# Attention in one core: roots and scaling one step up, gate projection ahead of the output product, decayed keys by doubling on ScalarE

**Profiler page.** How to read it: one execution, slowest core, us unless ns; L and a number is a source line. 1 busy time by engine, 2 the same in 40 slices (tenths; PEclk the granted TensorE clock), 3 DMA queues, 4 the chain that set the end, 5 groups by cost and what they waited for, 6 DMA issues and landing times. The chain is left out here.

```text
span 1677.9 us, 26310 instructions
## 1 busy us (share of the span) xinstructions
PE 1301.5 (78%) x9481; PEld 1020.8 (61%) x9481; DVE 1058.8 (63%) x2370; ACT 618.3 (37%) x1187; POOL 447.6 (27%) x300
## 2 busy tenths in 40 slices
PE   4638888889788869976677759986847988867876
PEld 3525766667577647752677757874736877753443
DVE  3827778778876743446777785577165669754443
ACT  2455445455545224422777713212110010013432
POOL 0015414423441400000000027888722213400010
PEclk9968999899989879998555558978878999988998
DMA  3000000000000001113100012334451000000101
GB/s 131 0 14 1 2 1 0 0 0 0 0 0 0 1 14 32 38 42 94 10 0 0 0 36 51 69 49 117 100 125 63 0 1 0 0 0 13 32 25 32
DMA packets 59994, 45.84 MB, mean 27 GB/s; under 512 B 13512, under 2 KB 54427, under 8 KB 58907
## 3 DMA queue, kind: packets, MB, share of 16 engines
q1 hardware_dynamic: 48644, 36.33, 7.1%
q0 software_dynamic: 11264, 8.66, 3.8%
q10 hardware_dynamic: 22, 0.01, 0.0%
HBM read 27.94 MB, written 17.04 MB: 27 GB/s over the span
## 5 line engine op out<-in xcount | busy, mean ns | idle before, releaser
L1541 POOL DMA_INDIRECT ex_sel<-rows,moe_lists x64 | 75.9, 1185 | 448.3 <-DVE moe_lists L1576 429.1
L1326 PE MATMUL banks<-moe_W,all_LM 128*128 (+1 forms) x512 | 117.5, 424 | 40.7 <-DVE all_LM L1426 40.7
L1326 PEld LDWEIGHTS banks<-moe_W,all_LM 128*128 128x128 f32 x512 | 111.6, 330 | 43.3 <-issue 39.8
L2369 PE MATMUL banks<-sc_YF,sc_inv 128*128 128x256 f32 x448 | 104.6, 398 | 23.8 <-POOL sc_YF L2407 23.8
L1468 POOL DMA_INDIRECT acc<-moe_y,moe_lists x64 | 107.8, 1685 | 31.2 <-issue 18.6
L2369 PEld LDWEIGHTS banks<-sc_YF,sc_inv 128*128 128x128 f32 x448 | 89.7, 201 | 38.7 <-issue 17.9
L984 DVE TENSOR_TENSOR at_pm<-banks,at_see 128x768 f32<-128x768 f32 x64 | 58.3, 952 | 74.5 <-PE banks L802 74.5
L2397 ACT COPY all_HX<-banks 128x512 f32<-128x512 f32 x32 | 18.8, 586 | 221.6 <-PE banks L2369 150.9
L802 PE MATMUL banks<-at_qc,at_kc 32*128 32x128 f32 x1280 | 79.1, 308 | 12.3 <-ACT at_pm L635 7.5
L635 ACT COPY at_pm<-banks 32x128 f32<-32x128 f32 (+1 forms) x192 | 56.5, 294 | 79.5 <-PE banks L802 77.7
L802 PEld LDWEIGHTS banks<-at_qc,at_kc 32*128 32x128 f32 x1280 | 64.2, 200 | 33.6 <-ACT at_pm L635 10.3
(11 more groups left out here) (512 smaller groups left out, 3235.8 us busy)
## 6 DMA issues: line engine op xcount, KB each, us to landing
tok_tok<-in_x SPq DMA_DIRECT2D x4, 1024.0 KB, 7.8
acc<-all_HX SPq DMA_DIRECT2D x16, 256.0 KB, 2.3
rows<-rl_xn SPq DMA_DIRECT2D x16, 256.0 KB, 2.4
ex_W<-in_L_ffn_W SPq DMA_DIRECT2D x16, 256.0 KB
out<-ff_yo SPq DMA_DIRECT2D x16, 256.0 KB, 2.2
all_LM<-in_c_fwd SPq DMA_DIRECT2D x1, 2816.0 KB, 11.9
sc_inv<-in_c_inv SPq DMA_DIRECT2D x1, 2816.0 KB, 9.7
ex_sel<-rows,moe_lists POOLq DMA_INDIRECT x64, 2.8
```

The source lines that it names most:

```text
L1326: ins = nc.tensor.matmul(ps[u][:, q, :], R[u][:, P * q:P * q + P], W2[:, i * 4 + u, :, :].rearrange("p a b -> p (a b)"), start=True, stop= ...
L1541: nc.gpsimd.indirect_dma_start(sel[e % 2][:, c, :], None, rows, bass.IndirectOffsetOnAxis(ap=lists[:, e, c:c + 1], axis=0)).then_inc(s_gat ...
L2369: ins = nc.tensor.matmul(pz[j % 4][:, W_ * h:W_ * h + W_], inv[:, at[c, h] + mat, :], YF[:, c, src, :], start=(n == 0), stop=(n == 2 * len ...
```

**Starting point.**

| what | before |
|---|---|
| median of three runs | 1681.05 us |
| the profiled execution's own time | 1679.75 us |
| its span | 1677.9 us |
| TensorE busy | 1301.5 us (78%) |
| VectorE busy | 1058.8 us (63%) |
| ScalarE busy | 618.3 us (37%) |
| GpSimd busy | 447.6 us (27%) |
| mean granted TensorE clock | 0.852 |
| first exponential of the queries, first to last row | 128.6 to 539.5 us |

**Computes.**

```python
q = jnp.exp(rmsnorm(xq @ Wq.T, rms_scale))
k = jnp.exp(rmsnorm(xk @ Wk.T, rms_scale))
v = xv_ @ Wv.T
g = jax.nn.sigmoid(xg @ Wg.T)
lam = jnp.exp(-jnp.exp(time_decay)).reshape(Hh, Dd)
def step(carry, inp):
    A, z = carry
    qt, kt, vt = inp
    A = lam[None, :, :, None] * A + kt[..., None] * vt[..., None, :]
    z = lam[None] * z + kt
    St = jnp.einsum('bhi,bhij->bhj', qt, A)
    Zt = jnp.einsum('bhi,bhi->bh', qt, z)
    return ((A, z), (St, Zt))
att = g * (S / Zs[..., None]).reshape(Bx, Tx, Cx) @ Wo.T
x = x + att
```

**Patch.** The keys decayed to the end of each level's block are no longer five products of GpSimd. GpSimd multiplies the keys once by decays inside blocks of 4; ScalarE then alternates, level by level from 4 up to 64, a copy of the left halves into `kc` and a scaling of the same halves by `lam` to the power of the level, which leaves the decays for the next level in `dk`, and at last those for the block of 128. The eight normalisations of the next row's tokens are woven between these steps, and all of it stands ahead of ScalarE's copies of the values. The queries' decays start at 1 in place of 0. TensorE takes the gate projection ahead of the previous row's output product. In the core the root, the broadcast and the scaling of the queries come one step earlier, the scaling of the keys too.

```diff
         PS = k["banks"]
         two_banks = lambda b, n=2 * HALF: PS[:, b:b + 2, :].rearrange("p a b -> p (a b)")[:, 0:n]
         S = {n: m.sem(n) for n in (
-            "in lam ready shift xn res turned hs diff mix proj projc xvc ss ssv root rms rb qn exp "
-            "v vT g vc01 vc23 vc4 kt u Zs rzb nearp nearc vsb vTsb gsb vcsb ktsb qk kend kc qc qin near1 near23 um state rz rg "
+            "in lam knear actK ready shift xn res turned hs diff mix proj projc xvc ss ssv root rms rb qn exp "
+            "v vT g vc01 vc23 vc4 kt u Zs rzb nearp nearc vsb vTsb gsb vcsb ktsb qk kend qc qin near1 near23 um state rz rg "
             "scoreA scoreB maskA maskB maskC av att wo x2 dveM dveO dveC dveF").split()}
         left = lambda t, h: t.rearrange("p (n s c) -> p n s c", s=2, c=h)[:, :, 0, :]
         right = lambda t, h: t.rearrange("p (n s c) -> p n s c", s=2, c=h)[:, :, 1, :]
@@ -538,15 +538,11 @@
 
                 def operands(b, first):
                     pool.wait_ge(S["exp"], 2 * b + 2)
-                    TT(tiles(dk[:, :]), tiles(kk[:, :]), rpw[:, 1:P + 1].unsqueeze(1).broadcast_to([P, TILES, P]),
-                       ALU.mult).then_inc(S["kend"], 1)
+                    TT(blocks(dk[:, :]), blocks(kk[:, :]), rpw[:, P + 1 - NEAR:P + 1].unsqueeze(1).broadcast_to([P, SEQ // NEAR, NEAR]),
+                       ALU.mult).then_inc(S["knear"], 1)
                     TT(near[0], q[:, :], kk[:, :], ALU.mult).then_inc(S["qk"], 1)
                     if not first:
                         pool.wait_ge(S["scoreB"], KS * b)
-                    for l, h in enumerate(LEVELS):
-                        ins = TT(kc[:, l, :].rearrange("p (n c) -> p n c", c=h), left(kk[:, :], h),
-                                 rpw[:, P - h:P].unsqueeze(1).broadcast_to([P, SEQ // (2 * h), h]), ALU.mult)
-                    ins.then_inc(S["kc"], 1)
                     TT(tiles(qin[:, :]), tiles(q[:, :]), pw[:, 1:P + 1].unsqueeze(1).broadcast_to([P, TILES, P]), ALU.mult).then_inc(S["qin"], 1)
 
                 nc.gpsimd.memset(half[:, :], 0.5).then_inc(S["ready"], 1)
@@ -561,13 +557,11 @@
 
             @block.scalar
             def _(act):
-                def new_tokens(b, first):
-                    if not first:
-                        act.wait_ge(S["turned"], 2 * b)
-                    for t in range(TILES):
-                        n = b * TILES + t
-                        ins = nc.scalar.activation(xn[:, t, :], H[:, n, :], ACT.Identity, bias=shift2[:, bass.ds(n, 1)], scale=rstd2[:, bass.ds(n, 1)])
-                    ins.then_inc(S["xn"], 1)
+                def new_token(b, t):
+                    n = b * TILES + t
+                    ins = nc.scalar.activation(xn[:, t, :], H[:, n, :], ACT.Identity, bias=shift2[:, bass.ds(n, 1)], scale=rstd2[:, bass.ds(n, 1)])
+                    if t == TILES - 1:
+                        ins.then_inc(S["xn"], 1)
 
                 def residual(b):
                     for t in range(TILES):
@@ -602,13 +596,35 @@
                     act.wait_ge(S["qn"], 4 * b + 2 * j + 2)
                     nc.scalar.activation(a[:, :], a[:, :], ACT.Exp, scale=k["rms"]).then_inc(S["exp"], 1)
 
+                def decayed(b, last):
+
+
+                    per = 2 * NL - 1
+                    for i in range(2 * NL):
+                        l = NL - 1 - i // 2
+                        h = LEVELS[l]
+                        kept = kc[:, l, :].rearrange("p (n c) -> p n c", c=h)
+                        if i:
+                            act.wait_ge(S["actK"], per * b + i)
+                        if i % 2 == 0:
+                            ins = nc.scalar.copy(kept, left(dk[:, :], h))
+                        else:
+                            ins = nc.scalar.activation(left(dk[:, :], h), kept, ACT.Copy, scale=pw[:, h:h + 1])
+                        ins.then_inc(S["actK" if i < per else "kend"], 1)
+                        if not last and i < TILES:
+                            new_token(b + 1, i)
+
                 def operands(b, first, last):
+                    act.wait_ge(S["knear"], b + 1)
+                    if not first:
+                        act.wait_ge(S["scoreB"], KS * b)
+                    if not last:
+                        act.wait_ge(S["turned"], 2 * b + 2)
+                    decayed(b, last)
                     act.wait_ge(S["v"], b + 1)
                     nc.scalar.copy(flat(v), two_banks(2)).then_inc(S["vsb"], 1)
                     act.wait_ge(S["vT"], b + 1)
                     nc.scalar.copy(vT[:, :], two_banks(6)).then_inc(S["vTsb"], 1)
-                    if not last:
-                        new_tokens(b + 1, False)
                     if not first:
                         act.wait_ge(S["att"], b)
                     act.wait_ge(S["g"], b + 1)
@@ -644,8 +660,8 @@
                                 keep_left(b + 1)
                             if k_ == 3:
                                 residual(b + 1)
-                            if k_ in (5, 6):
-                                exponential(b + 1, k_ - 5)
+                            if k_ in (4, 6):
+                                exponential(b + 1, k_ // 2 - 2)
 
                 act.wait_ge(S["lam"], 1)
                 nc.scalar.activation(lnl[:, 1:2], lnl[:, 0:1], ACT.Exp).then_inc(S["lam"], 1)
@@ -654,7 +670,8 @@
                 nc.scalar.activation(pw[:, :], up[:, :], ACT.Exp, scale=lnl[:, 0:1])
                 nc.scalar.activation(rpw[:, :], down[:, :], ACT.Exp, scale=lnl[:, 0:1]).then_inc(S["lam"], 1)
                 act.wait_ge(S["shift"], 1)
-                new_tokens(0, True)
+                for t in range(TILES):
+                    new_token(0, t)
                 keep_turned(0)
                 residual(0)
                 keep_proj(0, 1, True)
@@ -732,11 +749,11 @@
                     for name, b0, Wn, x_ in (("vT", 6, "Wv", 2), ("g", 0, "Wg", 3)):
                         if name == "vT":
                             pe.wait_ge(S["qn"], 4 * b + 4)
-                        elif not first:
-                            gather_out(b - 1)
                         for j in range(2):
                             ins = mm(PS[:, b0 + j, :], k[Wn][:, :], xm[x_][:, HALF * j:HALF * j + HALF], start=True, stop=True)
                         ins.then_inc(S[name], 1)
+                    if not first:
+                        gather_out(b - 1)
                     pe.wait_ge(S["xvc"], b + 1)
                     for name, b0, lo, hi, free in (("vc01", 2, 0, 2, "vsb"), ("vc23", 6, 2, 4, "vTsb"), ("vc4", 0, 4, 5, "gsb")):
                         pe.wait_ge(S[free], b + 1)
@@ -815,7 +832,7 @@
                     ins.then_inc(S["av"], 1)
 
                 def core(b, first, last):
-                    pe.wait_ge(S["kc"], b + 1)
+                    pe.wait_ge(S["kend"], b + 1)
                     pe.wait_ge(S["qc"], b + 1)
                     for k_ in range(KS):
                         if k_ % 2:
@@ -839,6 +856,8 @@
                             for n in range(k_, k_ + 4):
                                 mm(PS[:, 4 + n // 4, P * (n % 4):P * (n % 4) + P], state[:, n, :], qin[:, P * n:P * n + P],
                                    start=(n % 4 == 0), stop=False, skip_group_check=True)
+                        if k_ == 4 and not last:
+                            roots(b + 1, 0, False)
                         if k_:
                             values(k_ - 1)
                         if k_ == 0:
@@ -848,8 +867,8 @@
                             squares(b + 1)
                         if k_ == 2:
                             spread_sums(b, last)
-                        if k_ in (4, 5) and not last:
-                            roots(b + 1, k_ - 4, False)
+                        if k_ == 5 and not last:
+                            roots(b + 1, 1, False)
                     pe.wait_ge(S["maskA"], KS // 2 * (b + 1))
                     pe.wait_ge(S["maskB"], KS // 2 * (b + 1))
                     values(KS - 1)
@@ -932,7 +951,7 @@
                     pair(3).then_inc(S["near23"], 1)
                     for l, h in enumerate(LEVELS):
                         ins = TT(qc[:, l, :].rearrange("p (n c) -> p n c", c=h), right(q[:, :], h),
-                                 pw[:, 0:h].unsqueeze(1).broadcast_to([P, SEQ // (2 * h), h]), ALU.mult)
+                                 pw[:, 1:h + 1].unsqueeze(1).broadcast_to([P, SEQ // (2 * h), h]), ALU.mult)
                     ins.then_inc(S["qc"], 1)
                     dve.wait_ge(S["nearp"], 3 * b + 1)
                     dve.wait_ge(S["vTsb"], b + 1)
@@ -995,11 +1014,11 @@
                             if not first:
                                 out_stats(b - 1)
                         if k_ == 3:
+                            if not last:
+                                root_mean(stm, b + 1)
                             gate(b)
-                        if k_ == 4 and not last:
-                            root_mean(stm, b + 1)
```

(4 more changed lines are left out.)

**Forecast.** Two chains were taken to set a batch row's length: the core's query scaling and the operands stage, which becomes bound by ScalarE and TensorE. 1681 less 18 less 12 gave some 1651 us, shaded to 1653, between 1637 and 1673.

**Effect.** Change in run time: -1.6%.

The changed kernel takes 1652.43 us (median of four runs, 1651.04 to 1654.75) against 1681.37 us before (four runs as well, 1673.48 to 1681.97): a ratio of 0.9839, 95% interval 0.9812 to 0.9866, so 1.3 to 1.9% faster. The profiled execution took 1654.75 us, its span is 1653.0 us against 1677.9 us.

What follows compares the result with a forecast made beforehand.

Steps and rivals of the forecast that it cites:

- 18 us for the core: Core: scaling the next row's queries one step earlier saves about 2.6 us a row for seven rows.
- 12 us for the operands stages: Operands stage: bound by ScalarE and TensorE, it keeps about 1.5 us of VectorE's gain over eight rows.
- The stall in the core: Core: TensorE's 2.20 us wait for scaled queries before the keys' broadcast goes, with some semaphore time; about 2.6 us a row.
- VectorE's relief and ScalarE's load: Operands stage: VectorE 4 to 6 us shorter; ScalarE's ten operations, 6.2 us, put its value copy about 9 us after the exponential.
- the 1.5 us: Operands stage: the part of VectorE's gain expected to remain per row, over eight rows.
- The gate order: TensorE, operands stage: gate projection ahead of the output product, expected to hide under the stage's other changes.
- The way to the other side: ScalarE's steps over 1 us each, value copy 5 us later still: eight rows lose 40 us, near 1700; slower by over 0.5%: 0.07.

Runs made afterwards that it cites:

- the doubling alone: Kernel before with only the key decays moved to ScalarE, token operations woven in, and the queries' decays belonging to it; core and gate order as before: 1671.86 us, ratio 0.9961.
- the gate order alone: Kernel before with only the gate projection put ahead of the output product on TensorE: 1677.94 us, ratio 1.0007.

**Why the prediction was right, and which term was not.**

The predicted 1653 us and the measured 1652.43 us agree, but the two terms behind them, 18 us for the core and 12 us for the operands stages, did not come out so: in the traces they are 23.8 us and nothing. That the sum still came out to a microsecond is luck. The main cause of the 29 us is the move of root, broadcast, scaling and the queries' exponential one step up in the core: with that part alone on the kernel before, the time is 1655.95 us, 22.7 us under the 1678.67 us of before by the medians (ratio 0.9884, 0.9844 to 0.9925, so 12.6 to 26.2 us), and the seven stages from the next row's mixing to its keys' exponential fall from 232.0 to 210.5 us; in the full change they are 208.2 us.

**The stall in the core.** The prediction said that TensorE's 2.20 us wait for the scaled queries and some semaphore time would go, 2.6 us a row. That mechanism was right. The wait of 2.20 to 2.21 us stands in all 21 core stages of the three kernels without the move (before, the doubling alone, the gate order alone) and in none of the 35 of the five kernels with it. Eight of the 21 met no stretch at the half clock; they took 32.1 us each. In the kernel after, all seven take 29.7 to 29.9 us: 2.4 us less. Seven times 2.4 is 16.9 us, next to the 18 forecast. The other 7 us of the 23.8 us that the traces show are in the six rows before that ran above 32.14 us, and there the clock had fallen. These are windows of six microseconds in a slowed and in the undisturbed core stage before, the column behind the five engines being the granted clock:

```profile
360.00:366.00 6.00, 4.10 (x48) 3.21 (x48) 3.15 (x5) 2.28 (x5) 0.00 (x0) 0.72 0.00 0
419.00:425.00 6.00, 3.19 (x66) 2.36 (x64) 4.07 (x6) 2.39 (x5) 0.00 (x0) 1.00 0.00 0
```

and the same place of the kernel after:

```profile
348.00:354.00 6.00, 6.00 (x123) 4.95 (x121) 4.30 (x6) 2.63 (x7) 0.00 (x0) 1.00 0.00 0
```

TensorE was busy 3.19 us of six at the full clock, with the stall in it, and 6.00 us after. Within the first window the granted clock is 0.50, 1.2 GHz, from 362.1 to 365.5, right behind the 2.2 us (359.6 to 361.8) in which TensorE had waited. The page "TensorE: Matmul & The Clock Gate" of the Trainium skill, section "Part 1: The HAM clock gate", says that the throttled state is the default and activity releases it; the trace agrees in that only the two levels occur and that the clock fell behind TensorE's waits, but the same wait at 419.6 was left at 1.00, so the waits alone did not decide. In the kernel after, the half clock of these rows came in the operands stages instead; two of them, where it came 15 us into the stage, took 27.09 us where the others took 25.46. Over all eight traces 13 of the 21 core stages with the wait met the half clock and 5 of the 35 without it. That the removed wait caused the better clock in the core is therefore likely and not shown: no run changed the clock alone.

**VectorE's relief and ScalarE's load.** The prediction said that VectorE would get some 4 to 6 us shorter a row (its busy time fell by 28.8 us, 3.6 us a row), that ScalarE's ten operations would push its copy of the values to about 9 us after the keys' exponential, and that 1.5 us a row over eight rows, 12 us, would stay. This term was mis-sized. In the traces the seven operands stages got 2.4 us longer and the last row's 2.3 us shorter, nothing in sum; the doubling alone on the kernel before gave 6.8 us of medians (1671.86 us, ratio 0.9961, 0.9941 to 0.9982), and on top of the core's move and the gate order 3.6 us (1652.43 against 1656.05 us), which the intervals do not separate from nothing. The direction of the mechanism was right, ScalarE handing back most of the relief; the size was not. Three things were wrong in it. First, I took the 1.5 us as good for all rows: a middle row at the full clock did win 1.3 us (26.74 to 25.46), but the first row lost 3.9 us, since it has no output product and no closing of a previous row beside which ScalarE's chain could hide. TensorE waited 7.96 us there for the value copy, and its granted clock fell to 0.50 within that wait, so that the level products took 7.18 us where another row's take 4.70 (timeline of the kernel after, first row):

```profile
144.40 7.18 PE L762 MATMUL banks<-all_Wv,at_xvc 128*128 128x128 f32 x40 [7.96 <-ACT at_v L625]
```

Second, two rows met the low clock where it cost time, 1.6 us each. Third, the row that I measured from, 26.7 us from start of exponential to mixing, was the kind most disturbed on VectorE (below); rows two to seven before average 26.3 us. And the value copy came 11.7 us after the exponential and not 9, mainly because the eight token operations, 3.2 us in one piece before, do not only move: they move ahead of it.

That this chain bound the stage was tested from both sides. With four of the five key products left out and nothing put on ScalarE, the stages took 23.7 us, and 19.6 us in the first row: the gross relief is about 3 us against the 26.7 us of disturbed rows, and 4 us in the first. With the full doubling but ScalarE's two value copies taken in behind its sixth and eighth operation, the stages behind the first take 23.6 to 23.8 us as well and the kernel 1633.05 us, 19.4 us faster than the change. So in these rows the doubling is free once the copies do not stand behind it; as the change has it, some 1.8 us a row of the relief is handed back. In the first row the doubling is not free: 19.6 us without it, 24.7 us with the copies taken in, 27.6 us in the change, part of it by the clock.

**Why VectorE got faster at all.** The prediction said that GpSimd's key products ran beside VectorE, "whose five query products took 6.59 us". That reading was wrong in one point: in the trace before, the key products had ended (383.27) when the query products began (383.71). What ran beside those 6.59 us were GpSimd's `qin` product and its difference for the next row:

```profile
374.17 9.10 POOL L547 TENSOR_TENSOR at_kc<-at_k,at_rpw 128x512 f32<-128x512 f32 x5
...
383.23 2.42 POOL L550 TENSOR_TENSOR at_qin<-at_q,at_pw 128x1024 f32<-128x1024 f32 x1
```

The key products delayed other products of VectorE (`qz` took 2.29 us beside them and 1.21 us in the kernel after), and the query products only by what they push back: without them `qin` starts 7.9 us after the start of the keys' exponential and not 16.6 us, and the query products have VectorE's inputs to themselves. Even with the key products in place the 6.59 us is not fixed. With the core's move alone on the kernel before, two rows at the full clock:

```profile
315.27 2.41 POOL L550 TENSOR_TENSOR at_qin<-at_q,at_pw 128x1024 f32<-128x1024 f32 x1
315.73 6.59 DVE L936 TENSOR_TENSOR at_qc<-at_q,at_pw 128x512 f32<-128x512 f32 x5
...
428.21 5.42 POOL L550 TENSOR_TENSOR at_qin<-at_q,at_pw 128x1024 f32<-128x1024 f32 x1
428.68 3.09 DVE L936 TENSOR_TENSOR at_qc<-at_q,at_pw 128x512 f32<-128x512 f32 x5
```

In the first VectorE is held up and the operands stage takes 26.7 us, in the second GpSimd is and it takes 24.8 us, less than the 25.46 us of the kernel after. Among the 24 rows behind the first in the four kernels with all five key products, 13 were of the first kind and 3 of the second; the other 8 met the half clock and took 25.1 to 26.1 us. The forecast's 1.5 us a row was measured against the first kind alone. What decides between the two does not show: GpSimd starts 0.5 us ahead in both.

Where GpSimd has gone, VectorE's products are short, and where one remains, one engine waits it out. These two lines of the kernel after, from the timeline of one row, show it:

```profile
363.23 2.97 POOL L546 TENSOR_TENSOR at_qin<-at_q,at_pw 128x1024 f32<-128x1024 f32 x1
...
364.27 2.75 DVE L934 SCALAR_TENSOR_TENSOR at_xm<-at_q,at_pw,at_k 128x768 f32<-128x768 f32 x1
```

GpSimd's product ends at 366.20, VectorE's 0.82 us behind it, and a plain VectorE product of 128x768 from two SBUF tensors without GpSimd beside it took 0.96 us. The page "SBUF — State Buffer" of the Trainium skill, section "Who interferes with whom", states that a VectorE instruction with two SBUF inputs and a GpSimd instruction that reads SBUF contend for one exclusive lock, and that the order of issue decides which one is blocked. The ends of these two lines agree; in the pair of rows above the recorded starts have the same order and the outcomes differ, so there the recorded starts do not tell who is blocked.

**The gate order.** The prediction said that putting the gate projection ahead of the output product would hide under the rest. Alone it changed nothing (1677.94 against 1678.67 us).

**The way to the other side** was that each doubling step takes over 1 us, so that the value copy comes 5 us later than forecast. The steps took 0.61 and 0.71 us, and with a token operation between them they followed one another at 0.9 to 1.0 us; the last two, with none between, at 0.64 us. The copy came 2.7 us later than forecast, and in the traces the relief just covered it: operands stages and last row together stayed the same.

**What to carry to other kernels.**

A total that comes out is no proof of its terms: cut the traces at the same two events in every iteration, and compare stage by stage, first and last iteration apart. When work is moved to an idle engine, look at what stands behind it in that engine's order: here two copies that TensorE needed, placed behind a chain of 9 us, took back most of what the move had freed, and putting them into the chain was worth 19 us. And when a slow product is put down to what ran beside it, look up the start and end of both: here the neighbour was another one than assumed. A short operation that one engine waits for should sit in the last idle stretch of its own engine before the wait, not in the step where it is used.

**What the runs showed of the hardware.**

- ScalarE's strided copy of 128x512 from SBUF took 0.61 us, its activation with a per-partition scale 0.71 us, and chains of them ran without a visible gap for the dependence: ten such operations with eight short independent ones between in 9.0 us, and the last activation 0.64 us after the start of the copy that it reads.
- VectorE's product of 128x1024 from two SBUF tensors took 1.21 us with GpSimd still and 3.02 us with a GpSimd product of 2.72 us beside it. Its scan took 3.02 us beside GpSimd after and 2.62 us before, in both cases ending 2.14 us after GpSimd's product ahead of it had ended, and GpSimd's next product then took 4.36 us: either engine can be the one that waits. With the same recorded starts, GpSimd 0.5 us ahead, VectorE's five 128x512 products took 6.59 us beside a GpSimd product of 2.41 us in one row, and 3.09 us beside one of 5.42 us in another.
- TensorE's granted clock fell to 0.50 for stretches of some 3 to 14 us in places that differ from execution to execution. A stretch of 3.2 to 3.4 us in a core stage before cost 0.5 to 1.4 us; one of 3.4 us in an operands stage after cost nothing or 1.6 us, by where it fell.
